# An attention step with one row-max tile's products issued between the first score pair and the value products

### What does this kernel compute?

```python
scores = jnp.einsum('bhqd,bhkd->bhqk', q, k) / math.sqrt(HD)   # 16 heads, 1024 x 1024
attn = jax.nn.softmax(scores, axis=-1)
out = jnp.einsum('bhqk,bhkd->bhqd', attn, v)
...
return out @ Wo.T + bo
```

### Which lines change?

In each attention step the first of the two row-max tiles is issued after the first score pair and ahead of the value products. The second stays near the end of the step, and now comes before the transposition of the next half's maxima (`negmax_turn`, in step 5 of a half) where both came after it. The same work is done, with the same waits in `max_tile`, `score_tile` and `weigh`.

```diff
@@ in the loop over kt @@
                     if kt == 1:
                         pe.wait_ge(acc_read, 2 * (m + 1))
                         pe.wait_ge(negmax_copied, m + 1)
+                    n = next(maxima, None)
+                    if n is not None:
+                        max_tile(n)
                     if kt >= 1:
                         weigh(g, c, kt - 1)
                     elif m >= 1:
...
                     if not wide:
                         score_tile(g, c, kt, 2)
                         score_tile(g, c, kt, 3)
+                    n = next(maxima, None)
+                    if n is not None:
+                        max_tile(n)
                     if kt == 5 and m + 1 < 2 * NG:
                         pe.wait_ge(acc_read, 2 * (m + 2))
                         negmax_turn(m + 1, 1 - c)
-                    for n in (next(maxima, None), next(maxima, None)):
-                        if n is not None:
-                            max_tile(n)
```

### Where does the old version spend its time?

The page is one execution under the profiler, slowest core; times in us unless marked ns, Lnnn a source line. Parts: engine busy times, 40 slices in busy tenths (PEclk is TensorE's granted clock), DMA queues, the critical chain, the costliest instruction groups (busy, mean ns, idle before and its releaser), DMA issues.

```text
span 380.6 us, 5280 instructions
## 1 busy us (share of the span) xinstructions
PE 353.9 (93%) x1604; PEld 162.8 (43%) x1605; DVE 239.5 (63%) x301; ACT 199.6 (52%) x378; POOL 88.9 (23%) x111
## 2 busy tenths in 40 slices
PE   6599928968999999999999999999999999999995
PEld 2337603431333333323323333222666666566784
DVE  5749998997688887887888788854352112122113
ACT  1185411226778778787877878899122222232200
POOL 3904962524850100021030010132210000000043
PEclk9699976997999999999999999999999999999999
DMA  7917990000598078210004000073101111111025
GB/s 276 323 66 217 156 193 0 26 15 4 109 250 128 0 296 368 114 55 1 2 0 168 0 1 2 0 282 149 28 29 41 41 55 41 41 48 34 28 69 167
DMA packets 21905, 36.40 MB, mean 96 GB/s; under 512 B 3859, under 2 KB 16531, under 8 KB 20723
## 3 DMA queue, kind: packets, MB, share of 16 engines
q1 hardware_dynamic: 17199, 28.16, 25.9%
q0 software_dynamic: 1264, 4.06, 3.5%
q10 hardware_dynamic: 3424, 3.93, 3.0%
HBM read 26.88 MB, written 9.18 MB: 95 GB/s over the span
## 4 chain that ended last, share of the span: by engine, by line
PE 54%; issue 23%; DVE 15%; ACT 3%; POOL 2%; DMA 2%; POOLq 0%; ACTq 0%
PE ps L1009 17%; PE ps L1002 17%; PE ps L939 13%; DVE negmax L647 4%; DVE probs L579 3%; DVE arena L625 2%; POOL work L874 2%; PE ps L966 2%; DVE work L544 1%; PE ps L899 1%; ACT arena L386 1%; PE ps L1054 1%; PE ps L1085 1%; DVE den L679 1%; DMA work<-sorted_y,dest_i 1%
## 5 line engine op out<-in xcount | busy, mean ns | idle before, releaser
L647 DVE TENSOR_REDUCE negmax<-ps 128x1 f32<-128x1024 f32 x128 | 150.2, 1219 | 32.0 <-PE ps L939 32.0
L453 ACT ACTIVATE probs<-ps 128x512 f32<-128x512 f32 x256 | 136.9, 599 | 33.3 <-PE ps L1002 32.9
L939 PE MATMUL ps<-arena 96*128 96x512 bf16 x256 | 69.9, 389 | 13.4 <-DVE negmax L647 13.3
L1002 PE MATMUL ps<-arena 99*128 99x512 bf16 x256 | 78.9, 389 | 0.8 <-ACT probs L453 0.5
L1009 PE MATMUL ps<-probs,v_ones 128*32 128x512 f32 x512 | 69.1, 612 | 0.0
L1002 PEld LDWEIGHTS ps<-arena 99*128 99x128 bf16 x256 | 23.3, 97 | 85.5 <-ACT probs L453 71.3
L1085 PE MATMUL ps<-arena,v_ones 128*128 x120 | 54.1, 593 | 0.0
L939 PEld LDWEIGHTS ps<-arena 96*128 96x128 bf16 x256 | 24.4, 99 | 47.2 <-DVE negmax L647 20.8
L728 DVE COPY v_ones<-ps 128x256 f32<-128x256 f32 x15 | 6.3, 423 | 59.6 <-PE ps L1063 59.6
L966 PE MATMUL ps<-work 128*128 128x512 f32 x64 | 32.5, 626 | 0.0
L1085 PEld LDWEIGHTS ps<-arena,v_ones 128*128 128x128 f32 x120 | 21.8, 192 | 22.4 <-issue 22.4
(11 more groups left out here) (121 smaller groups left out, 304.3 us busy)
## 6 DMA issues: line engine op xcount, KB each, us to landing
arena<-gate_up SPq DMA_DIRECT2D x8, 1024.0 KB, 6.4
arena<-down SPq DMA_DIRECT2D x8, 512.0 KB, 7.2
arena<-parts_k SPq DMA_DIRECT2D x24, 128.0 KB, 4.3
arena<-parts_q SPq DMA_DIRECT2D x48, 64.0 KB, 4.2
sorted_x<-probs POOLq DMA_DIRECT2D x1, 1920.0 KB, 10.2
tile_x<-sorted_x SPq DMA_DIRECT2D x15, 128.0 KB, 2.1
sorted_y<-probs ACTq DMA_DIRECT2D x15, 128.0 KB, 1.7
parts_k<-arena SPq DMA_DIRECT2D x4, 384.0 KB, 2.6
```

The costliest lines, as they stand in the source:

```text
L453: nc.scalar.activation(probs[:, kt % 2, j, :], ps[:, bank, :], ACT.Exp, scale=HD ** -0.5).then_inc(probs_ready, 1)
L647: nc.vector.tensor_reduce(negmax[:, c, i:i + 1], ps[:, 2 + 2 * (i % 2):4 + 2 * (i % 2), :], AX.XY, ALU.max, negate=True).then_inc(max_read, 1)
L939: last = pe.matmul(ps[:, 2 + 2 * (n % 2) + kh, :], q_stack[0:KROWS, g, c, j, qt * P:(qt + 1) * P], k_stack[0:KROWS, g, j, kh * HALF:(kh + ...
L1002: pe.matmul(ps[:, bank, :], k_stack[0:ROWS, g, j, kt * P:(kt + 1) * P], q_stack[0:ROWS, g, c, j, :], start=True, stop=True).then_inc(score ...
```

### How fast was the old version?

| what | value |
|---|---|
| time, median of 3 runs | 384.45 us (382.13 to 385.47) |
| span of the profiled execution | 380.6 us |
| PE busy, matmul | 353.9 us (93%) |
| DVE busy | 239.5 us (63%) |
| ACT busy | 199.6 us (52%) |
| line 647, row-max reductions on DVE | 128 of 1219 ns |
| line 453, exponentials on ACT | 256 of 599 ns |
| chain that ended last | PE 54%, issue 23%, DVE 15%, ACT 3% |

### What was predicted before the run?

The prediction took a TensorE-ScalarE loop through two score banks to bound the kernel: 1.08 + 0.06 + 0.32 + 0.43 + 1.00 + 0.43 = 3.32 us a step, from 2.89; 52 x 0.43 = 22 us more gives 406 us, range 398 to 411.

### Faster or slower?

New time over old: 1.0501, so slower.

| | before | after |
|---|---|---|
| median | 384.06 us (382.13 to 385.47) | 402.5 us (402.26 to 403.08) |
| span of the profiled execution | 380.6 us | 400.8 us |
| period of a step with row-max tiles | 2.89 us | 3.32 us |

The ratio of after to before is 1.0501, with a 95% interval from 1.0455 to 1.0548: slower by 18.4 us. The period is the distance between the starts of two steps' value products (line 1009) in the timeline; in the kernel after all 50 distances between steps with row-max tiles are 3.32 us, also in the steps where the transposition of the maxima changed its place. Two of the thirteen later runs of the kernel before were slow ones (388.5 and 388.9 us), and where later runs are quoted, these two are left out.

What follows compares the result with a forecast made beforehand.

Steps and rivals of the forecast that it cites:

- the ring: Attention loop: TensorE and ScalarE bind each other through two score banks; step period 2.89 us, becoming 3.32 us.
- the exponentials, and not TensorE's order alone, bind the step: Attention step: the next second score tile waits for the second exponential pair, 1.08 us, within a 2.89 us period.
- a shelter: Step's end: 0.86 us of row-max products run while ScalarE works; 0.43 us moves out, delaying the third score tile.
- a more even supply: VectorE in the attention loop: tiles come more evenly, but two 1219 ns reductions fit either period, so no gain.
- The strongest way to the other side: Attention loop: TensorE's order binds, moved tile fills score-pair gaps, about 0.1 us a step saved, 379 us; over 1% faster: 0.04.
- The size, 22 us: Attention loop: 52 steps with row-max tiles times 0.43 us, all on the path, giving 406 us.
- The term for a step: Between second score tile and value products: the moved row-max tile adds 0.43 us to each step.
- 52 such terms: Attention loop: 52 steps hold row-max tiles, each counted as 0.43 us longer.

### Why was the prediction right, and where its size missed?

**The main cause.** TensorE and ScalarE pass score tiles through two PSUM banks and so close a ring of waits. In each step with row-max tiles, the second pair of exponentials must end before the next step's second score tile can load its weights, because its fourth score tile and that second tile share a PSUM bank. The value products that come next in TensorE's order read the same exponentials, so that TensorE has a second wait on them a little later; no run here separates the two. From there the ring goes on over the value products to the third score tile and to the next exponential pair. The change put one row-max tile, 0.43 us of products, from a place beside that ring, under the exponentials, into it. The period of a step rose from 2.89 to 3.32 us, and the time from 384.06 to 402.5 us.

**That the exponentials, and not TensorE's order alone, bind the step.** Right, though only just so before the change. With each exponential cut to 128 of its 512 columns the kernels before and after the change have the same period, 2.83 us. That is TensorE's own products; the ring took 2.89 us before, so only 0.06 us of the old step was waiting. The chain of waits before the change showed PE alone, since matmul records with modelled ends close such a hole: there it stands as a first score pair of 0.49 us, against 0.43 with short exponentials. The idle time between the weight loads of that pair showed it, 0.37 us before, and with short exponentials both loads lie within 0.31 us.

**That the moved products leave a shelter, the time under the exponentials, and become a term of the ring.** Right. With both row-max tiles in the ring the period was 3.75 us, which is 0.43 us more per tile; with the one tile moved behind the value products, still ahead of the third score tile, it stayed at 3.32 us and the kernel took 401.96 us. Neither the neighbours nor the parting of the two tiles matters; what counts is which side of the ring the tile is on.

**That VectorE gains nothing from a more even supply.** Right: its reductions take 1222 ns against 1219, and its wait for row-max products grew with the period, to 38.8 us from 32.0.

**The strongest way to the other side**, that TensorE's order binds and the moved tile fills gaps in the score pairs for 379 us. It did not happen: the score pair behind the value products takes 0.54 us in either order, also with short exponentials, so the row-max tile does not fill it. Where TensorE's order does bind, with short exponentials, the moved tile costs nothing, but it saves nothing either.

**The size, 22 us against 18.4 measured.** The term for a step, 0.43 us, was exact; the number of terms and the start of the loop were not. Between the value products 49 whole periods grew, from 141.50 us in sum (97.86 to 239.36) to 162.68 us (97.03 to 259.71), which is 21.2 us; the prediction counted 52 such terms. One period more, the first, went the other way: it took 4.62 us before and 3.32 us after, and the prediction had no term for it. The granted clock of the stretch in which it lies differs in the two profiled executions: 0.57 of full speed before, for the most part the lower of its two levels (1.2 and 2.4 GHz), and 1.00 after, the upper one. In the 5 us from 85 to 90 us TensorE's matmuls were busy for 3.56 us before and for 4.11 us after. That difference does not account for the clock: with both row-max tiles of a step ahead of the value products they were busy for 4.08 us, and the clock from 89 to 97 us was 0.66. Why it differs stays open. The busy time of each engine from 89 to 97 us, with the granted clock as the third number from the end, in the kernel before and then in the kernel after:

```profile
89.00:97.00 8.00, 7.38 (x22) 1.92 (x22) 3.75 (x5) 5.30 (x12) 4.85 (x6) 0.57 0.01 3
```

```profile
89.00:97.00 8.00, 7.20 (x30) 1.76 (x30) 7.48 (x9) 7.00 (x15) 4.67 (x5) 1.00 0.02 4
```

In these two executions the sum is 0.47 us (first value products at 93.24 and 93.71) - 1.30 + 21.2 = 20.4 us, and the spans differ by 20.2. The rest lies mostly in the kernel before: its span was 380.6 us in the profiled execution, and a time is some 1.9 us longer than its span, so that its median of 384.06 us stands an estimated 1.6 us above the execution whose rows the sum was taken from. Its spans vary, from 379.5 to 382.7 us in eleven later runs, and their median time of 383.3 us would make the change cost 19.2 us. Where its runs differ was not traced.

### What carries over to other kernels?

Where two engines pass tiles through few buffers, write down the ring: from the release of a buffer over what the in-order engine issues next to the release of the same buffer. Independent work costs nothing on the stretch where that engine waits for the other one, as long as it fits there, and at both other places tried here it cost its full 0.43 us, although the engine's total work is unchanged. A busy share of 92% or a chain on one engine does not tell which of the two binds. Nor does the idle time of weight loads in sum: 52.6 us were still put down to exponentials in the kernel before with these cut short, where they bound nothing. The wait at the one load that closes the ring tells more, 0.37 us before the change and gone with short exponentials, and a shortened version of the other engine's work settles it.

The Trainium skill, Perfetto Trace Analysis, "Optimization Strategy", says that a gap which repeats on the engine that should be saturated can mean too few PSUM buffers. The trace agrees in kind: the gap repeats each 3.32 us and ends with the release of one of two score banks. More banks for this part of the loop were not tried, as the row-max tiles and the accumulators hold the other six; the value products would still wait for the same exponentials.

### What did the runs show of the hardware?

The granted clock at the start of the loop was not the same from one profiled execution to the next: from 90 to 100 us it was 0.66 of full speed in the kernel before, 1.00 with one tile moved, ahead of the value products or behind them, and 0.66 with both moved ahead. At the lower clock the eight value products of a step took 1.93 us in the kernel before (at 93.24 us), and 1.06 us in the kernel after.

A wait for a DMA can appear in one execution and be absent in its neighbours. In the kernel before with its exponentials cut to 128 columns, ScalarE came to its first copy of an accumulator at 115.40 us and waited 3.91 us for the scatter of the tokens. In the kernel after with the same cut it came at 115.71 us, and in the two kernels with whole exponentials it began the copy at 117.67 and 119.34 us; none of these three waited for a DMA. Being early is therefore not enough to explain the wait, and why this scatter came later was not traced.
